# Weighing and adding the expert results of all eight token tiles on VectorE alone, pair by pair in load order

## The chip, the cores and the metric

One core of one Trainium2 chip. The metric is the device time of one execution in microseconds (us), as the median of several runs. The profile is of one execution, taken by the hardware profiler.

## What is computed

Two layers over 4 sequences of 256 tokens with 256 features (1024 tokens in all). Layer 0 is a cross-attention followed by a mixture of 64 small experts, layer 1 is a selective-scan mixer followed by a mixture of 32 experts. Each mixture takes the four best experts of every token and also has a shared expert. What matters here is the last step of each mixture. In the reference's words for layer 1, the experts are scanned with

```
out0 = shared_gate * shared_out
acc  = acc + w_e[:, None] * y        # y: result of expert e, w_e: its weight for each token, 0 if not chosen
```

and layer 0 does the same with its own weights. The residual stream is added, and the result of layer 1 is the output (1024 x 256, float32).

## The kernel before

The 1024 tokens are eight tiles of 128 tokens (tile a holds tokens 128a to 128a+127), kept in SBUF in `xr`, 128 partitions x 8 tiles x 256 features. TensorE, VectorE (DVE in the profile), ScalarE (ACT), GpSimd (POOL) and SyncE (SP, which issues most DMAs) each have an order of work written out by hand. Semaphores join them; `steps.mark` counts an instruction, `steps.settle` waits until all counted ones have finished.

Both mixtures end in the same way (`feed_forward` and what stands beside it). After each step of experts VectorE copies the result to `yb` (L1822), and GpSimd scatters its rows to DRAM by token and choice (`store`, L633). When all are stored, SP reads them back in `result_loads` (L483 waits, L487 loads): one DMA of 512 KB for each tile, 128 tokens x 4 choices x 256 features, in the order of tiles 0, 1, 2, 3, 6, 7, 4, 5. Tiles 0 to 3 go to one buffer (`head` in layer 0, the space of `hshT` in layer 1), tiles 4 to 7 to `xb`. Every pair of tiles has a semaphore, `results_loaded[a // 2]`. Then the results are combined:

- VectorE does tiles 0 to 5 (`DVE_TILES = 6`) in the pairs (0, 1), (2, 3), (4, 5): for each of four choices and both tiles one `scalar_tensor_tensor` (L1866), xr = result * weight + xr, 128 x 256 float32. That is eight instructions to a pair. In layer 0 each pair is followed by two `bn_stats` (L1877) for the norm that comes next.
- ScalarE does the weighing for tiles 6 and 7: eight activations (line 1394, under the helper's line L1141 in the profile) that scale the results in place and count up `scaled`.
- GpSimd does the adding for tiles 6 and 7 (`combine`, L676): eight `tensor_tensor`, each waiting for `scaled`, the last two counting up `late_combined`.

At the end VectorE waits for both counts, `combined` and `late_combined`. In layer 0 the two `bn_stats` of tiles 6 and 7 follow (`norm_statistics(given=DVE_TILES)`, L1418), then `bn_aggr` of all tiles (L1421), a square root on ScalarE, the norm (L1430), a gate, a transposition on TensorE (L1126) back into `xr`, the norm of layer 1, and layer 1's router. That layer scatters the token rows to DRAM from GpSimd (L663), runs its 24 steps of experts, and combines as described.

What else waits for `combined`: in layer 0 SP loads `down1_w` (L472, two DMAs of 1536 KB, into the space of `head`) after `combined` has reached 6. In layer 1 SP stores the output by pairs (L507): pairs (0, 1), (2, 3), (4, 5) as `combined` reaches 2, 4, 6, and then pair (6, 7) after `late_combined`. A fixed end of the program follows the last store's completion.

Of the kernel before, what the change touches and what calls it, by code (L numbers as in the profile page):

```python
# [15 lines left out]
U8 = mybir.dt.uint8  # L16
ALU = mybir.AluOpType
ACT = mybir.ActivationFunctionType
DVE_TILES = 6
AX = mybir.AxisListType.X  # L20

P = 128
# [99 lines left out]
def program(nc, t, out, stop=9):  # L122
    with ExitStack() as ctx:
        def sem(name):
            return ctx.enter_context(nc.semaphore(name))
# [152 lines left out]
        def results(moe, a):  # L278

            return yg[2 if a >= TILES // 2 else 0 if moe is moe0 else 1][:, a % 4]  # L280
# [34 lines left out]
        class Moe:  # L315


            def __init__(self, n, experts, rows, tokens, results):
                self.experts, self.blocks, self.steps = experts, rows // P, rows // STEP
                self.tokens, self.results = tokens, results  # L320
                self.logits_done = sem(f"logits_done{n}")
                self.key_ready = sem(f"key_ready{n}")
                self.exp_ready = sem(f"exp_ready{n}")
                self.chosen_ready = sem(f"chosen_ready{n}")
                self.cum_done = sem(f"cum_done{n}")
                self.tokens_stored = sem("tokens_stored") if n == 0 else None
                self.slots_ready = sem(f"slots_ready{n}")
                self.scattered = sem("scattered") if n == 1 else None
                self.late_h_ready = sem(f"sh_late_h_ready{n}")
                self.places_ready = sem(f"places_ready{n}")  # L330
                self.rows_done = sem(f"rows_done{n}")
                self.rows_ready = sem(f"rows_ready{n}")
                self.sh_gu_done = sem(f"sh_gu_done{n}")
                self.sh_silu_done = sem(f"sh_silu_done{n}")
                self.sh_h_ready = sem(f"sh_h_ready{n}")
                self.sh_y_done = sem(f"sh_y_done{n}")
                self.sh_y_added = sem(f"sh_y_added{n}")
                self.xt_done = sem(f"xt_done{n}")
                self.xt_copied = sem(f"xt_copied{n}")
                self.gu_done = sem(f"gu_done{n}")  # L340
                self.silu_done = sem(f"silu_done{n}")
                self.h_ready = sem(f"h_ready{n}")
                self.y_done = sem(f"y_done{n}")
                self.y_copied = sem(f"y_copied{n}")
                self.blocks_ready = sem("blocks_ready") if n == 1 else None
                self.h_turned = sem("h_turned") if n == 1 else None
                self.h_copied = sem("h_copied") if n == 1 else None

                self.tokens_loaded = (weights_loaded if n else [sem(f"tokens_loaded_{k}") for k in range(AHEAD)])

                self.early_h = EARLY_H[n]
                self.before = 0 if n == 0 else ROWS0 // STEP
                self.combined = sem(f"combined{n}")
                self.scaled = sem(f"results_scaled{n}")
                self.late_combined = sem(f"late_combined{n}")


        y_stored = [sem(f"y_stored_{k}") for k in range(STORES)]
# [17 lines left out]
        def _(sp):  # L376
# [90 lines left out]
            def load_down1():  # L467

                half = E1 // 2

                def load(part):
                    sp.dma_start(down1_w[0:H1, part * half * D:(part + 1) * half * D].rearrange("p (e d) -> p e d", d=D),  # L472
                                 t["experts1_d"][part * half:(part + 1) * half].rearrange("e p d -> p e d")
                                 ).then_inc(down1_loaded, 16)

                sp.wait_ge(moe0.combined, DVE_TILES)
                load(0)
                load(1)

# [18 lines left out]
                load_tokens1()  # L498
                result_loads(moe1)
            if stop >= 4:  # L500
                for a in range(0, TILES, 2):

                    if a < DVE_TILES:
                        sp.wait_ge(moe1.combined, a + 2)
                    else:
                        sp.wait_ge(moe1.late_combined, a + 2 - DVE_TILES)
                    sp.dma_start(dst_tokens(out)[:, a:a + 2, :], xr[:, a:a + 2, :]).then_inc(out_stored, 16)  # L507
                sp.wait_ge(out_stored, 16 * TILES // 2)
            else:
                if stop == 1:  # L510
                    sp.wait_ge(o_taken, BATCH + 1)
                elif stop == 3:
                    sp.wait_ge(z_added, BATCH)
                else:
                    sp.wait_ge(moe0.combined, DVE_TILES)
                    sp.wait_ge(moe0.late_combined, TILES - DVE_TILES)
                sp.dma_start(dst_tokens(out), xr[:]).then_inc(out_stored, 16)
                sp.wait_ge(out_stored, 16)

# [2 lines left out]
        def _(pool):  # L522
# [145 lines left out]
                    for s in range(moe.steps):  # L668
                        store(s)

            def combine(moe):

                for k in range(TOPK):
                    for a in range(DVE_TILES, TILES):
                        pool.wait_ge(moe.scaled, k * (TILES - DVE_TILES) + a - DVE_TILES + 1)
                        ins = nc.gpsimd.tensor_tensor(xr[:, a, :], xr[:, a, :], results(moe, a)[:, k, :], ALU.add)  # L676
                        if k < TOPK - 1:
                            steps.mark(ins)
                        else:
                            ins.then_inc(moe.late_combined, 1)  # L680
                    if k < TOPK - 1:
                        steps.settle()

            if stop >= 2:
                shared_h(moe0)
                expert_tokens(moe0)
                combine(moe0)
            if stop >= 4:
                shared_h(moe1)
                expert_tokens(moe1)  # L690
                combine(moe1)


        @block.tensor
# [440 lines left out]
        def _(act):  # L1135
# [145 lines left out]
            def feed_forward(moe, n):  # L1281
# [104 lines left out]
                if moe is moe1:  # L1386
                    copy_hidden(moe.steps - 1, (moe.steps - 1) % 2)

                act.wait_ge(moe.sh_y_added, 4)
                for k in range(TOPK):  # L1390
                    for a in range(DVE_TILES, TILES):
                        if k == 0:
                            act.wait_ge(results_loaded[a // 2], 64 if moe is moe1 else 32)
                        run(results(moe, a)[:, k, :], results(moe, a)[:, k, :], ACT.Copy, scale=wts[:, k, a:a + 1]
                            ).then_inc(moe.scaled, 1)

            if stop >= 2:
                feed_forward(moe0, 1)
            if stop >= 3:
# [9 lines left out]
        def _(dve):  # L1409
# [209 lines left out]
            def feed_forward(moe, n):  # L1619
# [237 lines left out]
                    dve.wait_ge(moe.sh_y_added, 4)  # L1857


                for first in range(0, DVE_TILES, 2):  # L1860
                    for k in range(TOPK):
                        for a in (first, first + 1):
                            if k == 0:
                                dve.wait_ge(results_loaded[a // 2], 64 if moe is moe1 else 32)
                            c = k * TILES + a
                            ins = v.scalar_tensor_tensor(xr[:, a, :], results(moe, a)[:, k, :], fw[:, c:c + 1], xr[:, a, :],  # L1866
                                                         ALU.mult, ALU.add)
                            if k < TOPK - 1:
                                steps.mark(ins)
                            else:  # L1870
                                ins.then_inc(moe.combined, 1)
                        steps.settle()
                    if moe is moe0:

                        dve.wait_ge(moe.combined, first + 2)
                        for a in (first, first + 1):
                            steps.mark(v.bn_stats(stats[:, a, :], xr[:, a, :]))  # L1877
                dve.wait_ge(moe.combined, DVE_TILES)
                dve.wait_ge(moe.late_combined, TILES - DVE_TILES)

            if stop >= 2:
                feed_forward(moe0, 1)
            if stop >= 3:
                norm_statistics(given=DVE_TILES)
                norm_scale(3)
                x5 = xn[:].rearrange("p (b c) l -> p b c l", c=IC)
                for b in range(BATCH):
                    dve.wait_ge(z_ready, b + 1)
                    v.tensor_tensor(x5[:, b], y_ssm[:, :, b * SEQ:(b + 1) * SEQ], x5[:, b], ALU.mult
                                    ).then_inc(z_gated, 1)  # L1890
                for b in range(BATCH):
                    dve.wait_ge(zT_done, b + 1)
                    v.tensor_tensor(xr[:, 2 * b:2 * b + 2, :], xr[:, 2 * b:2 * b + 2, :],
                                    bank[b][:].rearrange("p (a d) -> p a d", a=2), ALU.add).then_inc(z_added, 1)
                dve.wait_ge(z_added, BATCH)
# [71 lines left out]
```

## Time and profile before

| | us |
|---|---|
| median of 3 runs | 637.02 |
| lowest and highest | 634.99, 638.42 |
| the profiled execution's own time | 634.55 |
| its span, first to last instruction | 632.8 |
| mean granted TensorE clock, share of full speed | 0.934 |

The profile's times are counted from the start of the span. "Idle before" is the time in which an engine did nothing ahead of a group of instructions, with what it waited for. Instructions overlap a little on one engine, so that a run of eight takes less than eight times the duration of one.

### The profile page before, as it was taken

The numbers are of one execution on the slowest core, as the hardware profiler recorded it, in microseconds if no ns is written. First come the engines' busy times: TensorE is split into PE (matmuls) and PEld (weight loads), VectorE is DVE, ScalarE is ACT, GpSimd is POOL, SyncE is SP. The second block draws the span as 40 slices with busy tenths as digits, with TensorE's granted clock in tenths as the row PEclk, the third lists the DMA queues.
The fourth block names the chain that finished last, engine by engine and source line by source line (L and its number), as shares of the span: only waits on it lengthen the run. The fifth ranks groups of instructions, "written<-read, shape, count | busy, mean of one in ns | idle before, by whom it ended". The sixth has DMA issues, their size and how long they took to land.

```text
span 632.8 us, 10379 instructions
## 1 busy us (share of the span) xinstructions
PE 541.5 (86%) x3356; PEld 405.8 (64%) x3356; DVE 392.2 (62%) x1090; ACT 355.3 (56%) x846; POOL 323.9 (51%) x255
## 2 busy tenths in 40 slices
PE   7999998999999999996997987855899969999700
PEld 5865676777777777775643765645854856777500
DVE  3943246688788879999872653338856715655443
ACT  4856688999899989998334322003423206666401
POOL 2000000577687778888227777723017753666613
PEclk9999899999999999997999799885899979999955
DMA  8886900013211311420095693159962236551172
GB/s 293 281 287 243 362 1 0 2 67 133 68 66 66 133 66 66 133 70 0 3 379 173 214 351 110 69 185 378 313 120 97 91 132 204 152 153 69 38 243 89
DMA packets 53245, 93.34 MB, mean 148 GB/s; under 512 B 5552, under 2 KB 41800, under 8 KB 52944
## 3 DMA queue, kind: packets, MB, share of 16 engines
q1 hardware_dynamic: 44112, 75.05, 35.4%
q0 software_dynamic: 6912, 15.61, 7.3%
q10 hardware_dynamic: 2176, 2.10, 1.0%
q8 instruction: 25, 0.41, 0.3%
q14 instruction: 20, 0.16, 0.1%
HBM read 68.62 MB, written 27.39 MB: 152 GB/s over the span
## 4 chain that ended last, share of the span: by engine, by line


## 5 line engine op out<-in xcount | busy, mean ns | idle before, releaser
L633 POOL DMA_INDIRECT results_dram<-yb,row_put x80 | 80.3, 1003 | 49.4 <-DVE yb L1822 30.8
L592 POOL TENSOR_TENSOR y_ssm<-y_ssm,weighted 128x1024 f32<-128x1024 f32 x32 | 75.5, 2362 | 43.1 <-DVE weighted L1515 42.9
L1509 DVE TENSOR_TENSOR_SCAN bank<-bank,drive 128x512 f32<-128x512 f32 x64 | 78.5, 1227 | 1.9 <-POOL drive L573 0.3
L573 POOL TENSOR_TENSOR drive<-du_sb,b_bc 128x1024 f32<-128x1024 f32 x32 | 75.6, 2364 | 2.6 <-DMA c_bc<-bc_dram 2.6
L1141 ACT ACTIVATE probs<-probs,negmax 128x256 f32<-128x256 f32 x128 | 63.3, 501 | 7.9 <-DVE negmax L1488 7.8
L1141 ACT ACTIVATE sh_up<-bank 128x192 f32<-128x192 f32 (+2 forms) x56 | 21.9, 391 | 81.4 <-PE bank L923 47.8
L801 PE MATMUL bank<-vo_w,attT 128*128 128x256 f32 x256 | 62.5, 388 | 1.2 <-ACT attT L1141 0.7
L793 PE MATMUL bank<-ctxT,qT 128*128 128x256 f32 (+1 forms) x256 | 62.4, 388 | 0.0
L849 PE MATMUL bank<-probsT,ctxN_cur 128*128 128x512 f32 x128 | 60.7, 597 | 1.3 <-ACT probsT L1141 1.3
L787 PEld LDWEIGHTS bank<-xnT,qk_w 128*128 128x128 f32 x256 | 48.6, 190 | 19.3 <-issue 13.9
L787 PE MATMUL bank<-xnT,qk_w 128*128 128x256 f32 (+1 forms) x256 | 60.6, 379 | 0.0
L1141 ACT ACTIVATE xbT<-bank 128x512 f32<-128x512 f32 x40 | 23.6, 596 | 58.0 <-PE bank L967 58.0
L923 PE MATMUL bank<-xnT,shared_w 128*128 128x512 f32 x128 | 56.1, 595 | 0.0
L793 PEld LDWEIGHTS bank<-ctxT,qT 128*128 128x128 f32 x256 | 49.3, 193 | 9.6 <-ACT qT L1141 2.4
L1141 ACT ACTIVATE probs<-probs,rowinv 128x256 f32<-128x256 f32 x128 | 54.3, 499 | 0.4 <-DVE rowinv L1496 0.4
L1488 DVE CUSTOM_DVE_ANT_0 probs<-bank,mask_cur 128x256 f32<-128x256 f32 x128 | 46.5, 420 | 10.9 <-issue 10.9
L801 PEld LDWEIGHTS bank<-vo_w,attT 128*128 128x128 f32 x256 | 47.3, 195 | 7.6 <-ACT attT L1141 1.5
L1141 ACT ACTIVATE probsT<-bank 128x512 f32<-128x512 f32 x64 | 34.7, 594 | 29.0 <-PE bank L836 28.7
L705 PE MATMUL bank<-ident 128*128 128x128 f32 x196 | 30.4, 330 | 23.3 <-DMA xb<-results_dram 15.1
L1515 DVE TENSOR_TENSOR weighted<-bank,c_bc 128x512 f32<-128x512 f32 x64 | 44.2, 691 | 3.0
L705 PEld LDWEIGHTS bank<-ident 128*128 128x128 f32 x196 | 29.7, 244 | 23.8 <-issue 15.5
L1822 DVE COPY yb<-bank 128x512 f32<-128x512 f32 x40 | 27.4, 686 | 27.3 <-DMA results_dram<-yb,row_put 24.0
(198 smaller groups left out, 1106.3 us busy)
## 6 DMA issues: line engine op xcount, KB each, us to landing
ew<-in_experts_w SPq DMA_DIRECT2D x16, 768.0 KB, 7.7
b_bc<-bc_dram SPq DMA_DIRECT2D x16, 512.0 KB, 3.6
c_bc<-bc_dram SPq DMA_DIRECT2D x16, 512.0 KB, 4.7
slots_dram<-zeros SPq DMA_DIRECT2D x3, 2048.0 KB, 16.1
ew<-in_experts_gu SPq DMA_DIRECT2D x1, 6144.0 KB, 27.9
fold_w<-in_fold_w SPq DMA_DIRECT2D x8, 640.0 KB, 6.4
results_dram<-zeros SPq DMA_DIRECT2D x2, 2048.0 KB, 15.9
xb<-results_dram SPq DMA_DIRECT2D x8, 512.0 KB, 8.9
```

The lines of the kernel that those rows point to most:

```text
L573: nc.gpsimd.tensor_tensor(drive[:, c, :], du_sb[:, c, :], b_bc[:, BC_BUF[j], :], ALU.mult).then_inc(drive_set, 1)
L592: nc.gpsimd.tensor_tensor(y_ssm[:, c, :], y_ssm[:, c, :], weighted[:, c, :], ALU.add).then_inc(y_added, 1)
L633: nc.gpsimd.indirect_dma_start(out=moe.results, out_offset=bass.IndirectOffsetOnAxis(ap=row_put[:, 2 * s + u:2 * s + u + 1], axis=0), in_= ...
L705: mm(free_bank[:, 0:P], ident[:], ident[:], start=True, stop=True)
L787: ins = mm(bank[into][:, j * SEQ:(j + 1) * SEQ], qk_w[:, hp, j, c, :], xnT[:, c, bass.ds(b * SEQ, SEQ)], start=(c == 0), stop=(c == DC - 1))
L793: ins = mm(bank[1 + j // 2][:, j % 2 * SEQ:(j % 2 + 1) * SEQ], qT[:, hp % 2, j * P:(j + 1) * P], ctxT[:, bass.ds(b * SEQ, SEQ)], start=Tru ...
L801: ins = mm(bank[6][:, a * D:(a + 1) * D], attT[:, hp % 2, (2 * j + a) * P:(2 * j + a + 1) * P], vo_w[:, hp, j, :], start=(hp == 0 and j == ...
L849: ins = mm(bank[TURNED_BANK][:], ctxN_cur[:, s, :], probsT[:, hp % 2, s, :], start=(s == 0), stop=(s == 1))
L923: ins = mm(bank[first + h][:], shared_w[:, w * 1024 + c * SHARED + j * P: w * 1024 + c * SHARED + (j + 1) * P], xnT[:, c, h * 512:(h + 1) ...
L1141: return nc.scalar.activation(out_, in_, func, **kw)
L1488: ins = v.tensor_tensor_reduce(out=probs[:, hp % 2, j, :], in0=bank[1 + j // 2][:, j % 2 * SEQ:(j % 2 + 1) * SEQ], in1=mask_cur[:, 0:SEQ], ...
L1509: v.tensor_tensor_scan(bank[STATE_BANK][:], bank[DECAY_BANK[h]][:], drive[:, c, r], 0.0, ALU.mult, ALU.add).then_inc(scan_done, 1)
```

## The change

VectorE takes all eight tiles, in the pairs (0, 1), (2, 3), (6, 7), (4, 5), which is the order of their loads. The eight activations of ScalarE, the eight adds of GpSimd and both semaphores go, in each of the two layers. In layer 0 the statistics of tiles 6 and 7 are taken after their pair, so `norm_statistics` has no tile left. SP's load of `down1_w` waits for all eight tiles. The output is stored in the new order of pairs.

```diff
-DVE_TILES = 6
+COMBINE_ORDER = (0, 1), (2, 3), (6, 7), (4, 5)
...
-                self.scaled = sem(f"results_scaled{n}")
-                self.late_combined = sem(f"late_combined{n}")
...
-                sp.wait_ge(moe0.combined, DVE_TILES)
+                sp.wait_ge(moe0.combined, TILES)
                 load(0)
                 load(1)
...
-                for a in range(0, TILES, 2):
-
-                    if a < DVE_TILES:
-                        sp.wait_ge(moe1.combined, a + 2)
-                    else:
-                        sp.wait_ge(moe1.late_combined, a + 2 - DVE_TILES)
+                for a, tiles in ((0, 2), (2, 4), (6, 6), (4, 8)):
+
+                    sp.wait_ge(moe1.combined, tiles)
                     sp.dma_start(dst_tokens(out)[:, a:a + 2, :], xr[:, a:a + 2, :]).then_inc(out_stored, 16)
...
-            def combine(moe):
-
-                for k in range(TOPK):
-                    for a in range(DVE_TILES, TILES):
-                        pool.wait_ge(moe.scaled, k * (TILES - DVE_TILES) + a - DVE_TILES + 1)
-                        ins = nc.gpsimd.tensor_tensor(xr[:, a, :], xr[:, a, :], results(moe, a)[:, k, :], ALU.add)
...
-                act.wait_ge(moe.sh_y_added, 4)
-                for k in range(TOPK):
-                    for a in range(DVE_TILES, TILES):
-                        if k == 0:
-                            act.wait_ge(results_loaded[a // 2], 64 if moe is moe1 else 32)
-                        run(results(moe, a)[:, k, :], results(moe, a)[:, k, :], ACT.Copy, scale=wts[:, k, a:a + 1]
-                            ).then_inc(moe.scaled, 1)
...
-                for first in range(0, DVE_TILES, 2):
+                for tiles in COMBINE_ORDER:
                     for k in range(TOPK):
-                        for a in (first, first + 1):
+                        for a in tiles:
...
-                        dve.wait_ge(moe.combined, first + 2)
-                        for a in (first, first + 1):
+                        dve.wait_ge(moe.combined, 2 * COMBINE_ORDER.index(tiles) + 2)
+                        for a in tiles:
                             steps.mark(v.bn_stats(stats[:, a, :], xr[:, a, :]))
-                dve.wait_ge(moe.combined, DVE_TILES)
-                dve.wait_ge(moe.late_combined, TILES - DVE_TILES)
+                dve.wait_ge(moe.combined, TILES)
...
-                norm_statistics(given=DVE_TILES)
+                norm_statistics(given=TILES)
```

## Rows read from the trace of the kernel before

**Rows 1.** The page, part 1: busy time, share of span and instructions by engine

```profile
PE 541.5 (86%) x3356; PEld 405.8 (64%) x3356; DVE 392.2 (62%) x1090; ACT 355.3 (56%) x846; POOL 323.9 (51%) x255
```

**Rows 2.** Timeline of VectorE, end of layer 0: start, us, what [idle before]

```profile
428.42 3.63 DVE L1866 SCALAR_TENSOR_TENSOR xr<-head,wts,xr 128x256 f32<-128x256 f32 x8 [0.34 <-DMA head<-results_dram]
432.15 0.75 DVE L1877 BATCH_NORM_STATS2 stats<-xr 128x6 f32<-128x256 f32 x2
434.42 5.64 DVE L1866 SCALAR_TENSOR_TENSOR xr<-xb,wts,xr 128x256 f32<-128x256 f32 x8 [1.51 <-DMA xb<-results_dram]
440.16 0.75 DVE L1877 BATCH_NORM_STATS2 stats<-xr 128x6 f32<-128x256 f32 x2
440.83 0.73 DVE L1418 BATCH_NORM_STATS2 stats<-xr 128x6 f32<-128x256 f32 x2
441.60 0.64 DVE L1421 BATCH_NORM_AGGREGATE moments<-stats 128x2 f32<-128x6 f32 x8
```

**Rows 3.** Timeline of VectorE, end of layer 1

```profile
609.69 3.63 DVE L1866 SCALAR_TENSOR_TENSOR xr<-hshT,wts,xr 128x256 f32<-128x256 f32 x8 [10.34 <-DMA hshT<-results_dram]
613.50 3.63 DVE L1866 SCALAR_TENSOR_TENSOR xr<-hshT,wts,xr 128x256 f32<-128x256 f32 x8 [0.18 <-DMA hshT<-results_dram]
619.41 5.64 DVE L1866 SCALAR_TENSOR_TENSOR xr<-xb,wts,xr 128x256 f32<-128x256 f32 x8 [2.28 <-DMA xb<-results_dram]
```

**Rows 4.** Timelines of ScalarE and GpSimd, tiles 6 and 7, both layers

```profile
431.49 3.30 ACT L1141 ACTIVATE xb<-xb,wts 128x256 f32<-128x256 f32 x8 [29.50 <-DMA xb<-results_dram]
432.08 6.38 POOL L676 TENSOR_TENSOR xr<-xr,xb 128x256 f32<-128x256 f32 x8 [14.90 <-ACT xb L1141]
...
616.51 3.30 ACT L1141 ACTIVATE xb<-xb,wts 128x256 f32<-128x256 f32 x8 [19.11 <-DMA xb<-results_dram]
617.11 6.36 POOL L676 TENSOR_TENSOR xr<-xr,xb 128x256 f32<-128x256 f32 x8 [13.49 <-ACT xb L1141]
```

**Rows 5.** Timeline of VectorE, single instructions of the last pair

```profile
622.91 0.83 DVE L1866 SCALAR_TENSOR_TENSOR xr<-xb,wts,xr 128x256 f32<-128x256 f32 x1
623.67 0.47 DVE L1866 SCALAR_TENSOR_TENSOR xr<-xb,wts,xr 128x256 f32<-128x256 f32 x1
624.58 0.48 DVE L1866 SCALAR_TENSOR_TENSOR xr<-xb,wts,xr 128x256 f32<-128x256 f32 x1
```

**Rows 6.** SP's queue at the end: last two output issues, and its wait

```profile
625.08 0.37 SPq L507 DMA_DIRECT2D out<-xr  x1
625.50 0.47 SPq L507 DMA_DIRECT2D out<-xr  x1
...
SPq L123 <- DMA out<-xr: 2.0, 1, 2.0
```

**Rows 7.** Windows: PE, PEld, DVE, ACT, POOL busy, PEclk, DMA share, GB/s

```profile
626.00:627.60 1.60, 0.00 (x0) 0.00 (x0) 0.00 (x0) 0.00 (x0) 0.00 (x0) 0.50 0.95 323
```

**Rows 8.** Timelines of TensorE, VectorE and GpSimd, from layer 0's end to the experts

```profile
446.38 3.34 PE L1126 MATMUL bank<-ident,xn 128*128 128x128 f32 x16 [2.17 <-DVE xn L1889]
...
461.89 0.42 DVE L1639 COPY logits<-bank 128x256 f32<-128x256 f32 x1 [4.38 <-PE bank L889]
...
472.88 1.01 POOL L663 DMA_INDIRECT slots_dram<-xn,slot_i  x1 [3.39 <-DVE slot_i L1687]
...
512.66 8.54 PE L705 MATMUL bank<-ident 128*128 128x128 f32 x48 [6.02 <-DMA slots_dram<-xn,slot_i]
```

**Rows 9.** Windows around the transposition: where the granted clock (seventh figure) falls and rises

```profile
446.80:447.20 0.40, 0.40 (x5) 0.22 (x3) 0.40 (x2) 0.40 (x1) 0.00 (x0) 0.90 1.05 369
...
450.40:450.80 0.40, 0.40 (x5) 0.40 (x5) 0.37 (x2) 0.00 (x0) 0.00 (x0) 0.83 1.06 372
```

**Rows 10.** SP's load of down1_w: timeline, and KB each, us to landing

```profile
440.08 12.82 SPq L472 DMA_DIRECT2D down_w<-in_experts_d  x2
...
down_w<-in_experts_d SPq DMA_DIRECT2D x2, 1536.0 KB, 23.2
```

More of the change, by code:

```diff
@@ L514, in _ @@
                 else:
-                    sp.wait_ge(moe0.combined, DVE_TILES)
-                    sp.wait_ge(moe0.late_combined, TILES - DVE_TILES)
+                    sp.wait_ge(moe0.combined, TILES)
                 sp.dma_start(dst_tokens(out), xr[:]).then_inc(out_stored, 16)
@@ L669, in expert_tokens @@
                         store(s)
-            def combine(moe):
-                for k in range(TOPK):
-                    for a in range(DVE_TILES, TILES):
-                        pool.wait_ge(moe.scaled, k * (TILES - DVE_TILES) + a - DVE_TILES + 1)
-                        ins = nc.gpsimd.tensor_tensor(xr[:, a, :], xr[:, a, :], results(moe, a)[:, k, :], ALU.add)
[L677 to L682, printed above, removed]
             if stop >= 2:
@@ L686, in _ @@
                 expert_tokens(moe0)
-                combine(moe0)
             if stop >= 4:
@@ L690, in _ @@
                 expert_tokens(moe1)
-                combine(moe1)
         @block.tensor
```

## The prediction

> **What bounds the kernel now.** I read the page first: TensorE is busy for 86% of the span and VectorE for 62% [rows 1]. So over the whole kernel VectorE has room, but that share is an average, and the change touches two short stretches, the ends of the two mixtures, in which TensorE has nothing to do. So I read VectorE's timeline there, then those of ScalarE, GpSimd and SP.
>
> At the end of layer 0 VectorE finishes the pair (2, 3) and its statistics at 432.15 + 0.75 = 432.90. It idles 1.51 us for the load of pair (4, 5), takes 5.64 us for that pair where the pair before took 3.63, does four statistics, and goes on to the aggregation at 441.60 [rows 2]. At the end of layer 1 it idles 2.28 us after pair (2, 3), takes 5.64 us again and ends at 625.05 [rows 3]. Meanwhile ScalarE started on pair (6, 7) at 431.49 and 616.51, so this pair had landed by then, and GpSimd's adds ended at 438.46 and 623.47 [rows 4]. Both are before VectorE's own end (440.06 and 625.05): in both layers VectorE ends last, and the two helpers set nothing directly.
>
> They do set something indirectly. In the last pair one instruction that starts at 622.91, with GpSimd still adding, lasts 0.83 us, and the next, at 623.67, just after GpSimd's end, 0.47 us, the third shown 0.48 [rows 5]. The source buffer is the same and so is the work. Five of the eight are such slow ones: 619.41 to 623.67 is 4.26 us for five, 0.85 each, against 3.63 / 8 = 0.45 in the pairs before. So the 2.01 us by which the last pair is longer I put down to GpSimd's adds running beside it. The DMA is no better suspect: the pairs before run at 0.45 while the loads of the next are still coming.
>
> **The change, layer 0.** Removed: eight activations and eight adds, none on the path. Added to VectorE: eight `scalar_tensor_tensor`, 3.63 us. The two statistics of tiles 6 and 7 only move forward. Pair (6, 7) had landed by 431.49, before VectorE is free at 432.90, so the 1.51 us of waiting are filled. Pair (4, 5) had landed by 434.42, and will be waited for no more, as VectorE comes to it after 437. Each pair costs 3.63, then a step of 0.10 to its statistics (428.42 + 3.63 = 432.05, next at 432.15), then 0.75. For the step into a pair without a load to wait for there is no row. I take the same 0.10; from below it is 0, since instructions of one engine overlap, and from above 0.18, the step into layer 1's second pair, which includes some waiting [rows 3]. Two pairs are 2 x (0.10 + 3.63 + 0.10 + 0.75) = 9.16, so the statistics end at 432.90 + 9.16 = 442.06. Before they ended at 440.83 + 0.73 = 441.56. **Layer 0: +0.50 us**, with bounds +0.3 and +0.7. Put otherwise: 3.63 more work, less 2.01 of slowness and 1.51 of idling, and some 0.4 of steps.
>
> Does this reach the end? The chain behind is VectorE's norm, TensorE's transposition, which had waited 2.17 us for VectorE, the router, and GpSimd's 32 scatters, the first of which waited 3.39 us for VectorE's slots and the last of which TensorE waited for [rows 8]. All is chained to VectorE's end, so I pass on 0.50 in full; from below 0, if a load or TensorE should cover it somewhere.
>
> One unknown lies in that chain. TensorE's granted clock falls from its full level of 2.4 GHz to 1.2 GHz at about 447.1, after TensorE had idled to 446.38, and comes back at about 450.5 [rows 9]. The idle time will be 2.17 + 0.50 = 2.67. If the fall stays where it is, a few more of the 16 transpositions of 3.34 us run at the low level; if none was left at the full one, that would be at most the 0.7 us up to 447.1 taken at half speed. I take 0 for this, as a shift of everything by 0.5, and keep +0.5 as the upper end.
>
> SP's load of `down1_w` now waits for all eight tiles, at about 441.2 where it was 440.08. Behind it in SP's queue are the loads of layer 1's tokens after the eighth step, which wait for TensorE beyond 520. The second was issued about 6.4 us after the first, half of the 12.82, and landed some 23.2 after that, so by about 470 [rows 10], and TensorE's experts come after 521 (512.66 + 8.54) [rows 8]. Cover: over 50 us; nothing. The vanished ScalarE and GpSimd instructions had only idling behind them.
>
> **The change, layer 1.** VectorE ends pair (2, 3) at 613.50 + 3.63 = 617.13; pair (6, 7) had landed by 616.51, pair (4, 5) by 619.41. So (6, 7) ends at 617.13 + 0.10 + 3.63 = 620.86 and (4, 5) at 624.59, after 625.05 before: **-0.46 us**, bounds -0.3 and -0.66.
>
> **The output.** Before, the last two pairs became ready together: their stores were issued at 625.08 and 625.50, and SP waited 2.0 us after that [rows 6]. The bytes of both moved from 626.0 to 627.6, at 323 GB/s [rows 7]: 0.8 us each. After the change pair (6, 7) is stored from 620.9 on, beside VectorE's last pair, and one store is left. It is issued at 624.6, its bytes start 0.9 later (as 625.08 to 626.0) and end at 626.3 instead of 627.6: another -0.8. From below -0.8; from above 0, if the last store completes no sooner for being alone. **Output: -0.8 us.**
>
> **Sum:** +0.50 - 0.46 - 0.8 = -0.8 us. Against the profiled execution: 634.55 (a span of 632.8 and 1.75 around it) becomes 633.8. That execution is 2.47 below the median, so by the median 637.02 becomes 636.2, 0.12% faster, where about 0.5% (3.2 us) is what a measurement of this kernel can tell from no change. The bounds give 0 - 0.66 - 0.8 = -1.5 and +0.7 + 0.5 - 0.3 = +0.9.
>
> A page speaks against this change. The Trainium skill, "Perfetto Trace Analysis", section "Optimizing Scalar/DVE Operations", says that where VectorE is saturated, giving work to ScalarE or even GpSimd may pay, and warns in the same place that GpSimd and VectorE share a port. By the first half alone, taking the pair back would cost its full 3.63 us in each layer less the idling filled, which would come to 1.5 to 3 us more than my sum; the trace bears out the warning, in both layers.
>
> **Rivals.**
>
> *The slowness is not GpSimd's doing* (slower, 4%). If the last pair stays at 5.64 us without the adds beside it, because of its place or its buffer, the change adds 2.01 in each layer to my sum: -0.8 + 4.0 = +3.2 us, 640.2. It decides from five slow instructions to a pair on. If all sixteen of (6, 7) and (4, 5) ran at 0.85, a pair would cost 6.8, and the two layers 4 x 3.17 = 12.7 more: 648.9. For it: both layers show the same 5.64, and only with `xb` as source. Against it: from 623.67 on the same buffer is read at the fast pace, at the very moment GpSimd stops [rows 4, 5].
>
> *Layer 0's half microsecond is absorbed* (12%, within no change). Then only layer 1's part is left, -1.3 us: 635.7. Against it: every wait that I find behind it leads back to VectorE [rows 8].
>
> *The clock makes layer 0 dearer and the store saves nothing* (12%, within no change). +0.5 + 0.5 - 0.46 = +0.5 us: 637.6. For it: the idle time ahead of TensorE's transposition grows, right where the clock falls [rows 9].
>
> *The freed engines matter more than I see* (faster, 5%). To be faster by 3.2 us, about 2.4 more than my sum would have to go. The sole stock of that size is VectorE's idling, 1.51 and 2.28, which I have counted. If a pair landed earlier for want of ScalarE's and GpSimd's traffic in `xb`, nothing would come of it, as VectorE is then busy to the end. 633.8 would be its time.
>
> **How the numbers follow.** My forecast has 63%, the two rivals beside it 12% each, all within 0.5%: 0.87. The faster and the slower rival take 5% and 4%, and the medians themselves, whose runs differ by 3.4 us, 2% to each side: 0.07 and 0.06. The range takes the bounds, -1.5 and +0.9 on 637.02, and the spread of the runs, 2.0 below and 1.4 above their median: 633.6 to 639.2.
>
> **What would show it.** In the profile after: no scaling on `xb` by ScalarE and no L676-like adds; in both layers 32 instructions of 0.48 us with no idling between pairs (2, 3), (6, 7), (4, 5), all four runs 3.63 us; in layer 0 the aggregation near 442.1, and the first scatter of layer 1 near 473.4; in layer 1 the last pair ending 7.5 us after the end of (2, 3) instead of 7.9; SP's last store alone, the DMA busy 0.8 us at the end instead of 1.6. A last pair still at 5.64 us, a load waited for ahead of (6, 7), or layer 1's experts starting more than 1 us later than their chain was shifted would make the prediction wrong.

## The result, and the profile after

The changed kernel takes 629.32 us (median of 4 runs, 627.25 to 631.74) where the kernel before takes 636.06 (4 runs, 634.99 to 638.42; the 637.02 above is without the fourth): a ratio of 0.989, 95% interval 0.984 to 0.994. That is 6.7 us or 1.1% faster. I had forecast 0.8 us. Repeated later with 6 runs, the ratio was 0.989 again (0.984 to 0.994). The profiled execution of the changed kernel took 630.03 us, with a span of 628.3 and a mean granted clock of 0.943.

VectorE's timeline of the changed kernel at the end of layer 0, the counterpart of [rows 2]:

```profile
430.08 3.62 DVE L1837 SCALAR_TENSOR_TENSOR xr<-head,wts,xr 128x256 f32<-128x256 f32 x8
433.80 0.75 DVE L1848 BATCH_NORM_STATS2 stats<-xr 128x6 f32<-128x256 f32 x2
434.47 3.62 DVE L1837 SCALAR_TENSOR_TENSOR xr<-xb,wts,xr 128x256 f32<-128x256 f32 x8
438.19 0.75 DVE L1848 BATCH_NORM_STATS2 stats<-xr 128x6 f32<-128x256 f32 x2
438.86 3.61 DVE L1837 SCALAR_TENSOR_TENSOR xr<-xb,wts,xr 128x256 f32<-128x256 f32 x8
442.58 0.75 DVE L1848 BATCH_NORM_STATS2 stats<-xr 128x6 f32<-128x256 f32 x2
443.44 0.64 DVE L1392 BATCH_NORM_AGGREGATE moments<-stats 128x2 f32<-128x6 f32 x8
```

And at the end of layer 1, the counterpart of [rows 3]:

```profile
611.49 7.17 DVE L1837 SCALAR_TENSOR_TENSOR xr<-hshT,wts,xr 128x256 f32<-128x256 f32 x16 [10.36 <-DMA hshT<-results_dram]
618.58 7.17 DVE L1837 SCALAR_TENSOR_TENSOR xr<-xb,wts,xr 128x256 f32<-128x256 f32 x16
```

The last pairs run at the fast pace, 3.6 us each, and VectorE does not idle between the pairs. The end of the program tells the rest. These are the closing instructions of the engines in the kernel before (duration in ns three times, then the start; PEldq and SPq are the queues of TensorE and SyncE):

```profile
L123 PEldq DRAIN  x1: 987/987/987, 597.7 to 597.7; - x1
L123 POOLq DRAIN  x1: 10778/10778/10778, 621.8 to 621.8; - x1
L123 DVEq DRAIN  x1: 17/17/17, 625.4 to 625.4; - x1
L123 SPq DRAIN  x1: 7/7/7, 628.2 to 628.2; - x1
L123 SPq EVENT_SEMAPHORE  x1: 17/17/17, 632.7 to 632.7; - x1
```

and the same in the changed kernel:

```profile
L123 POOLq DRAIN  x1: 12062/12062/12062, 602.4 to 602.4; - x1
L123 DVEq DRAIN  x1: 17/17/17, 626.1 to 626.1; - x1
L123 SPq DRAIN  x1: 7/7/7, 628.1 to 628.1; - x1
L123 SPq EVENT_SEMAPHORE  x1: 17/17/17, 628.2 to 628.2; - x1
```

Each engine ends with a DRAIN, then all meet in a barrier. GpSimd's DRAIN is issued while its last instructions still run, so its start says little; its end does. Before, it ended at 621.8 + 10.78 = 632.6, which is 9.1 us after GpSimd's last add (623.47 [rows 4]) and 4.4 us after SP was through (628.2). Now it ends at 602.4 + 12.06 = 614.5, again 9.1 us after GpSimd's last instruction, here a scatter that ended at 605.39, and 13 us ahead of SP:

```profile
604.41 0.98 POOL L627 DMA_INDIRECT results_dram<-yb,row_put  x1 [0.31 <-issue]
```

The waits of SP's queue say the same. In the kernel before:

```profile
SPq L123 <- PEq L123: 4.6, 1, 4.6
```

In the changed one:

```profile
SPq L123 <- DMA out<-xr: 1.8, 1, 1.8
SPq L123 <- PEq L123: 0.2, 1, 0.2
```

The 4.6 us are put down to PE's queue, but PE's own DRAIN had ended near 599; the one that came last was GpSimd's.

I cut the two executions at the same events, beginning with SP's first result load of layer 0 (418.53 and 420.40), as the changed kernel's execution happens to reach it 1.87 us later, after a stretch in which no instruction differs:

| stretch | before | after | difference | forecast |
|---|---|---|---|---|
| first result load of layer 0 to aggregation | 23.07 | 23.04 | -0.03 | +0.50 |
| from there to layer 1's first combining | 168.09 | 168.05 | -0.04 | 0 |
| layer 1's combining on VectorE | 15.36 | 14.26 | -1.10 | -0.46 |
| from there to SP's closing DRAIN | 3.15 | 2.35 | -0.80 | -0.8 |
| from there to the end | 4.6 | 0.2 | -4.4 | 0 |
| sum | | | -6.37 | -0.76 |

-6.37 plus the 1.87 ahead gives the -4.5 between the spans; the medians, which average such luck, differ by 6.7. The first and the third row hold some luck too, as the loads do not land alike in every execution; the traces of the runs below tell how much, and the section on why the prediction was wrong takes it apart.

### The profile page after: what moved, and what is told of

Its sections match the earlier page's. It is cut to its first block, busy times and chain, and to the rows that moved or that the text cites. A ratio compares the mean times of both kernels' runs of the same rounds, so it can differ in the third digit from the quotient of the medians.

```text
span 628.3 us, 10357 instructions
## 1 busy us (share of the span) xinstructions
PE 540.0 (86%) x3356; PEld 404.6 (64%) x3356; DVE 394.8 (63%) x1106; ACT 349.1 (56%) x830; POOL 311.9 (50%) x239
## 4 chain that ended last, share of the span: by engine, by line
PE 42%; POOL 15%; DVE 14%; issue 14%; DMA 6%; ACT 6%; SPq 1%; ACTq 1%; POOLq 1%; DVEq 0%
PE bank L993 5%; POOL slots_dram L657 4%; PE bank L772 4%; DVE xr L1837 4%; PE bank L780 4%; PE bank L828 4%; PE bank L766 4%; POOL drive L567 4%; POOL results_dram L627 4%; ACT probs L1120 3%; PE bank L1019 3%; PE bank L815 2%; PE bank L946 2%; PE bank L902 2%; DVE bank L1480 2%
```

## The experiments

Theory A: the end of the program waited for GpSimd's closing DRAIN, which ends 9.1 us after GpSimd's last instruction. Theory B: the gain is VectorE's faster pace and filled idling in both layers. Theory C: chance ahead of the change.

**The change in one layer.** From the kernel before, with the new order on VectorE and the helpers gone in layer 1 only (or in layer 0 only):

```diff
-                combine(moe1)
...
-                    for a in range(DVE_TILES, TILES):
+                    for a in range(DVE_TILES, TILES) if moe is moe0 else ():
...
+                order = COMBINE_ORDER if moe is moe1 else ((0, 1), (2, 3), (4, 5))
+                for tiles in order:
```

> The kernel before, with the change made in layer 1 alone. Theory A: the gain is GpSimd's closing DRAIN, which ends 9.1 us after GpSimd's last instruction and holds the end of the program; it goes once GpSimd has no adds at the end of layer 1. Then this kernel has all of the gain: about 6.3 us, near 629.8, ratio 0.990, GpSimd's DRAIN ending near 614 and the span ending within 0.3 us of SP's own end. Theory B: the gain is VectorE's faster pace and filled idling, alike in both layers: half of it, 3.4 us, near 632.7, ratio 0.9945. Theory C: the two kernels differ by chance in the stretches ahead: no gain, ratio 1.000.

> The kernel before, with the change made in layer 0 alone. Theory A: no gain, within 0.3 us, near 636, ratio 1.000, with GpSimd's DRAIN again ending after SP's last store has landed. Theory B: half of the gain, 3.4 us, near 632.7, ratio 0.9945. Theory C: ratio 1.000 too.

Layer 1 alone: 0.992 (0.989 to 0.995), 629.97 us, the whole gain within the interval. GpSimd's DRAIN ended at 600.6 + 12.06 = 612.7, and the span at 626.7, 0.3 after SP's DRAIN:

```profile
L124 POOLq DRAIN  x1: 12062/12062/12062, 600.6 to 600.6; - x1
L124 SPq DRAIN  x1: 7/7/7, 626.4 to 626.4; - x1
```

Layer 0 alone: 1.003 (1.000 to 1.006). B's halves are out, and so is C. Layer 0 alone even seemed to lose 1.8 us, more than A allows. The timelines of VectorE and ScalarE show one cause:

```profile
444.24 0.20 DVE L1428 RECIPROCAL rstd<-rstd 128x8 f32<-128x8 f32 x1 [1.71 <-ACT rstd L1141]
```

```profile
442.61 1.28 ACT L1141 ACT_TABLE_LOAD   x1 [40.44 <-DVE stats L1423]
```

My edit had left ScalarE's wait for `sh_y_added` standing with nothing behind it, and the automatic load of the square root's table now came behind the wait for the statistics, on the path: VectorE waited 1.71 us instead of 0.37. So I took that wait out, too (`return` ends ScalarE's part of layer 0's mixture there):

```diff
+                if moe is moe0:
+                    return
                 act.wait_ge(moe.sh_y_added, 4)
```

> As the kernel with the change in layer 0 alone, but without the wait on the shared expert's adding that was left on ScalarE there with nothing behind it. In that kernel's profile ScalarE loaded its table for the square root only at 442.61, after VectorE's statistics, and VectorE waited 1.71 us for the root instead of 0.37. If that cost the 1.3 us and the change in layer 0 itself neither gains nor loses: ScalarE's table load near 402, VectorE's wait 0.37 again, near 636, ratio 1.000. If layer 0's part costs something of its own, as the prediction's +0.5 us would have it: 636.5, ratio 1.001, which these runs can hardly tell; the two profiles' stretch from SP's first result load to VectorE's aggregation tells it (23.07 us in the kernel before).

Measured 1.001 (0.998 to 1.004), the table load at 404.80, VectorE's wait 0.37 again. From first result load to aggregation 421.34 to 444.15, 22.81 us. Layer 0's part costs nothing that the times can tell. That the late table load made the whole program longer is not shown by them either: the intervals 1.000 to 1.006 and 0.998 to 1.004 overlap, and only VectorE's wait is clear.

**Late work on GpSimd, put back in doses.** The changed kernel, with an instruction that nothing depends on, after 8, 6 or 4 combined tiles:

```diff
                 expert_tokens(moe1)
+                pool.wait_ge(moe1.combined, 8)
+                nc.gpsimd.memset(zeros[:], 0.0)
```

> The changed kernel, with one memset of 128 x 256 on GpSimd after all eight tiles of layer 1 are combined; no result and no other engine depends on it. Theory A: GpSimd's DRAIN then ends 9.1 us after it, about 635.2 of the span where the span was 628.3, so 7 us are lost again: near 636.3, ratio 1.000 to the kernel before. Theory B: nothing changes against the changed kernel, near 629.3, ratio 0.989.

> The changed kernel, with the memset on GpSimd after six tiles. Theory A: it ends near 622.5, GpSimd's DRAIN near 631.6, 3.4 us after SP's end: near 633, ratio 0.995, half way between the changed kernel and the one with the memset after eight tiles.

> The changed kernel, with the memset on GpSimd as soon as four tiles of layer 1 are combined, 7.2 us before VectorE's end. Theory A: it starts near 618.7 of the changed kernel's profile and ends near 619.0, so GpSimd's DRAIN ends near 628.1, together with SP's own end: no loss or at most 0.5 us, near 629.6, ratio 0.990. If only the presence of late work on GpSimd counted, and not its time: as with the memset after eight tiles, ratio 1.00.

| | ratio to before | last GpSimd instruction ends | GpSimd's DRAIN ends | SP's DRAIN |
|---|---|---|---|---|
| after 8 tiles | 1.003 (1.000 to 1.006) | 625.06 | 634.1 | 627.0 |
| after 6 tiles | 0.997 (0.993 to 1.000) | 620.24 | 629.3 | 625.7 |
| after 4 tiles | 0.991 (0.987 to 0.994) | 620.17 | 629.2 | 629.2 |

The rows of the first, from GpSimd's timeline and its closing instructions:

```profile
624.75 0.31 POOL L672 MEMSET zeros<- 128x256 f32 x1 [20.97 <-DVE xr L1839]
```

```profile
L123 POOLq DRAIN  x1: 9395/9395/9395, 624.7 to 624.7; - x1
L123 SPq DRAIN  x1: 7/7/7, 627.0 to 627.0; - x1
```

and of the last:

```profile
L123 POOLq DRAIN  x1: 9395/9395/9395, 619.8 to 619.8; - x1
L123 SPq DRAIN  x1: 7/7/7, 629.2 to 629.2; - x1
```

A memset of 0.31 us costs the whole gain again (1.003 where the changed kernel has 0.989), although VectorE's last two pairs take 7.17 us as in the changed kernel. It is 9.1 us from its end to the DRAIN's in all three, and only its place decides whether that shows: after four tiles it just meets SP's end.

**The adds kept, but earlier.** In the kernel before, ScalarE and GpSimd help in layer 1 on the pair loaded first, (0, 1); VectorE does (2, 3), (6, 7), (4, 5):

```diff
+def helped(moe):
+    return (0, 1) if moe.blocks == BLOCKS else (6, 7)
...
-                    for a in range(DVE_TILES, TILES):
+                    for a in helped(moe):
...
+                order = ((0, 1), (2, 3), (4, 5)) if moe is moe0 else ((2, 3), (6, 7), (4, 5))
```

> The kernel before, with ScalarE and GpSimd helping in layer 1 on the pair that is loaded first, (0, 1), and VectorE doing (2, 3), (6, 7), (4, 5). GpSimd's eight adds stay and so does their contention with VectorE, but they end some 6 us sooner. Theory A: GpSimd's DRAIN ends near 626, ahead of SP's last store near 628, so 4 to 5 us are gained: near 631.6, ratio 0.993. Theory B: adds and contention are as before, so no gain: near 636, ratio 1.000.

Measured 0.994 (0.991 to 0.996), 631.68 us. The adds ran from 611.66 to 617.93 and GpSimd's DRAIN ended at 616.3 + 10.76 = 627.1; SP's came at 629.5. VectorE's pair beside the adds was slowed, to 4.99 us:

```profile
615.06 4.99 DVE L1870 SCALAR_TENSOR_TENSOR xr<-hshT,wts,xr 128x256 f32<-128x256 f32 x8 [14.27 <-DMA hshT<-results_dram]
619.96 7.17 DVE L1870 SCALAR_TENSOR_TENSOR xr<-xb,wts,xr 128x256 f32<-128x256 f32 x16
```

It is the pair in `hshT` this time, and those in `xb` are fast: the slowness goes with GpSimd's adds and not with the buffer. Nor is it ScalarE's weighing, which had ended at 611.07 + 3.30 = 614.37, before this pair began.

**The DRAIN itself.** The kernel before, with the closing DRAIN of GpSimd left out, and, separately, with a DRAIN more, ahead of the adds:

```diff
-        block = ctx.enter_context(nc.Block())
+        block = ctx.enter_context(nc.Block(no_gpsimd_drain=True))
```

```diff
                 expert_tokens(moe1)
+                pool.drain()
                 combine(moe1)
```

> The kernel before, with GpSimd's closing DRAIN left out; each of GpSimd's transfers has been waited for by then. Theory A: the program ends with SP's last store, 4.5 us sooner: near 631.4, ratio 0.993; what is left to the changed kernel (2 us more) is then VectorE's faster end of layer 1. Theory B: near 636, ratio 1.000.

> The kernel before, with one DRAIN on GpSimd between the last scatter of layer 1's experts and the adds of tiles 6 and 7, where GpSimd idled 13 us for the results. If the closing DRAIN works off what GpSimd's 144 gathers and scatters have left, then this one takes the 9.1 us there, hidden (from about 603.6 to 612.7, adds from 617), and the closing one ends within 1 us of the last add: the program ends with SP, near 631.5, ratio 0.993, with all adds and the contention still there. If each DRAIN takes 9 us whatever came ahead of it: near 636, ratio 1.000.

Without the DRAIN: 0.994 (0.991 to 0.998), 633.34 us, with SP waiting 0.2 us where it had waited 4.6. With one more: also 0.994 (0.991 to 0.997), 631.65 us. Its adds, its two DRAINs and SP's:

```profile
616.86 6.36 POOL L676 TENSOR_TENSOR xr<-xr,xb 128x256 f32<-128x256 f32 x8 [14.16 <-ACT xb L1142]
L691 POOLq DRAIN  x1: 12063/12063/12063, 599.7 to 599.7; - x1
L123 POOLq DRAIN  x1: 1762/1762/1762, 621.5 to 621.5; - x1
L123 SPq DRAIN  x1: 7/7/7, 627.9 to 627.9; - x1
```

The added one ends at 599.7 + 12.06 = 611.8, in GpSimd's idle time, 9.1 us after the last scatter (602.70). The closing one ends at 623.3, with the last add (616.86 + 6.36 = 623.22). So the 9.1 us are paid once, by the first DRAIN behind the scatters, and are not a price of every DRAIN. VectorE's last pair was still at 5.72 us here, so this gain owes nothing to its pace.

**What is left over.** Is it something that GpSimd's transfers leave behind? GpSimd issues 144 gathers and scatters in this kernel (80, 32 and 32 by the DMA view; the 184 in an expectation is my miscount). I timed the DRAIN in small programs that compute nothing of the two layers, with scatters ahead of it:

```diff
+            for n in range(SCATTERS):
+                nc.gpsimd.indirect_dma_start(out=scratch, ..., in_=zeros[:, 0, :], ...).then_inc(scattered, 16)
+                pool.wait_ge(scattered, 16 * n + 16)
+            pool.wait_ge(stored, 16)
+            nc.gpsimd.memset(last[:], 0.0)
```

> Nothing of the two layers is computed: GpSimd sets the output's tiles to zero, scatters one tile of rows to a scratch tensor, waits until SP has stored the output, and does one memset of 128 x 256. If the 9.1 us belong to the DRAIN as such, GpSimd's DRAIN ends about 9.1 us after the memset here too; if they belong to what this kernel left pending on GpSimd (its 184 scatters and gathers), much sooner, under 2 us.

> Nothing of the two layers is computed: 16 scatters of one tile by GpSimd to a scratch tensor, each waited for, then a memset of 128 x 256. With one scatter GpSimd's closing DRAIN ended about 0.2 us after the memset. If the DRAIN's time grows with the transfers issued (9.1 us for 144, 0.06 each): about 1 us after the memset.

> As with 16 scatters, but 144 of them. If the DRAIN's time grows with the number of transfers that GpSimd has issued, and with nothing else of the big kernel: 9.1 us after the memset. If it doesn't: under 1 us.

> As 16 scatters alone, but issued back to back to 16 scratch tensors with one wait at the end. With a wait after each, GpSimd's closing DRAIN ended 1.4 us after the memset. If the DRAIN's time follows the number of transfers whatever their pace: 1.4 us again. If it follows how many were in flight together: more, 1.5 to 3 us.

> As 144 scatters alone, but issued back to back with one wait at the end. With a wait after each, the closing DRAIN ended 2.6 us after the memset, against 9.1 us in the full kernel, which issues its 144 at 1.29 us and less often waits. If the pace makes the difference: near 9 us. If not: 2.6 us again, and the rest lies in what else the full kernel does.

The last two have the wait once, behind the loop. From the memset's end to the DRAIN's end: 0.2 us after 1 scatter, 1.4 after 16, 2.6 after 144. Back to back it was 1.4 and 2.6 again. The timeline and the closing DRAIN of the last:

```profile
191.79 0.31 POOL L38 MEMSET last<- 128x256 f32 x1 [1.49 <-DMA scratch<-zeros,row]
```

```profile
L13 POOLq DRAIN  x1: 2935/2935/2935, 191.8 to 191.8; - x1
```

So the DRAIN takes longer after more scatters, but not in proportion, and neither their number nor their pace makes 9.1 us: my rule of 0.06 us for each was wrong for 144. Each of these is a single run. A program with more scatters also has more instructions on GpSimd, and none of them has a gather, so what the DRAIN works off, and what makes 9.1 us of 2.6, stays open.

## Why the prediction was wrong

**The failed step: the end of the program.** I wrote that ScalarE's and GpSimd's instructions were "none on the path", that "the two helpers set nothing directly", and that they "had only idling behind them". I compared GpSimd's last add, 623.47, with VectorE's end, 625.05, and stopped there. Behind the add was GpSimd's closing DRAIN, 9.1 us, ending 4.4 us after SP. I had even taken the end of the program behind the last store as fixed. Taking the adds away put that DRAIN beside the loads: -4.4 us, where the sum had 0. The waits of SP's queue, from which I took the 2.0 us of [rows 6], had one line more, the 4.6 us shown above; asking what ended them would have found it. That the DRAIN held the end is shown by the memsets, by the kernel without the DRAIN, and by the one with an early DRAIN.

**Layer 0, +0.50 forecast.** The mechanism held: 3.6 us more work against 2.0 of slowness and 1.5 of idling. The step into a pair was mis-sized. I took 0.10, but the first instruction starts 0.08 before the statistics ahead of it end (433.80 + 0.75 = 434.55, next at 434.47): a pair costs 4.39 us, not 4.58. From the start of pair (2, 3) to the aggregation it is 443.44 - 430.08 = 13.36 us, and 13.35 to 13.37 in all seven traces with this order, where the kernel before took 441.60 - 428.42 = 13.18: +0.2, and more than that in executions in which pair (4, 5) lands sooner (12.41 in the kernel without the DRAIN, which has the old order). That the table has -0.03 is luck: in this execution pair (2, 3) was not waited for (0.34 before). The stretch behind took 168.05 us, 168.09 before, so nothing was added there, and the longer idle time of TensorE ahead of its transposition (3.30 us, 2.17 before) cost nothing.

**Layer 1's combining, -0.46.** Right in direction, mis-sized by the same two steps: without the wait for pair (2, 3) it took 15.16 to 15.20 us in the five traces with the old order and 14.26 to 14.35 in five with the new one, so about -0.85. Most of the rest of the table's -1.10 is a load that happened to land sooner (0.18 of waiting in the kernel before, none after). This wait varies from execution to execution, as in the changed kernel measured again:

```profile
612.34 3.63 DVE L1837 SCALAR_TENSOR_TENSOR xr<-hshT,wts,xr 128x256 f32<-128x256 f32 x8 [0.96 <-DMA hshT<-results_dram]
```

**The output, -0.8.** As forecast: one store was left at the end, issued at 625.78, and SP's end came 0.80 us sooner after VectorE's. The other traces agree: 3.08 to 3.15 us with the old order, 2.28 to 2.35 with the new one.

**The slowness of the last pair** was put down rightly to GpSimd's adds. The warning in the Trainium skill, "Perfetto Trace Analysis", section "Optimizing Scalar/DVE Operations", that offloading between GpSimd and VectorE might not help as they share a port, agrees with all three cases: 5.64 us beside adds, 3.6 without, 4.99 beside a part of them.

**The rivals.** That the freed engines matter more than I saw had the right sign and 5% (0.07 for faster by over 0.5%). But I looked for its place in VectorE's idling, found too little there, and gave it no size of its own. That the slowness is not GpSimd's doing is out, by the 3.6 us pairs. The clock made nothing dearer: it was at its low level from about 447.8 to 451.2, where it had been from 447.1 to 450.5, 3.4 us both times, and the transposition took 3.41 us instead of 3.34. The range, 633.6 to 639.2 (its own terms give 633.5 to 639.3), left out a mechanism and not a size, so no widening by the terms of the sum would have held 629.3.

## What to carry to other kernels

An engine's last instruction isn't its end. Before calling an engine's work at the end of a program hidden, look at its closing DRAIN, and compare the ends of those with the end of the last store. If GpSimd's closing DRAIN is long, as it was here behind 144 gathers and scatters, give GpSimd nothing to do late, or put a DRAIN of its own into its last idle time. Here the first took 4.4 us off the end, while VectorE's work and the output gave some 1.5 more (0.85 + 0.8 - 0.2), together 5.9 of the 6.7 us, whose interval reaches from 3.8 to 10; and the second gained 4 us with everything else left as it was. And when an edit takes instructions from ScalarE, see where its table load lands: a wait left behind with nothing to guard made VectorE wait 1.3 us longer.

## What the runs showed of the hardware

GpSimd's closing DRAIN ended 9.1 us after its last instruction, be that an add, a memset or a scatter, and even if 13 us of idling lay between the last scatter and the adds: idle time alone did not shorten it, a DRAIN in that time did. The Trainium skill, "VectorE: DVE Perf Modes", section "The DRAIN you can't avoid", speaks of boilerplate DRAINs of about 12 ns, constant on all five engines. SP's 7 ns and VectorE's 17 agree with it here, and so do the 7 to 10 ns of SP, ScalarE, TensorE and VectorE in the small programs. ScalarE's DRAIN of 3,106 ns in the kernel before was issued at 616.7, under its last activations, and ended with them at 619.8. GpSimd's 10,778 ns don't, and by the page's figure the end of this kernel would have been SP's, 4.4 us sooner than it was.
